# Attention stage: two groups of TensorE products issued as two halves of 64 stationary columns

## The chip, the cores and the metric

The kernel runs on all 8 cores of one Trainium2 chip. Each core runs the same program; only its own slice of result rows differs. The metric is the device time of the slowest core in microseconds (us). The program before was timed three times: 696.74, 697.03 and 698.45 us, median 697.03 us.

## What is computed

The reference is a stack of four layers on `x` (16 batches, 512 rows, 128 features) with one adjacency matrix. Cut to what matters here:

```python
x = x + gnn0(layernorm(x), adj)      # graph attention: softmax over leaky scores, then attention @ Wh
x = x + ffn0(layernorm(x))           # a mamba2 block; its step sizes are dt = softplus(h @ W_in[:, 640:644] + dt_bias)
x = x + gnn1(layernorm(x), adj)      # 8 Euler steps: h + dt*(a*0.5*(adj@h - h) + h@w_eff - h + x0)
x = x + ffn1(layernorm(x))           # 8 experts, mixed by a router
```

The third layer is linear in `adj`, so the kernel works with powers of the scaled adjacency matrix `L`. Each core needs only its own 64 rows of each power. These are kept turned, in `m.RT` (128 partitions, 4 tiles, 9 powers, 64 columns), and power k is made from power k-1 by products with `L`. The kernel makes some of these powers during the attention stage.

## The kernel before

The program is hand-scheduled. Each engine has its own instruction list, and semaphores order them. The stages are setup, attention (some 60 to 213 us), mamba (to 534 us), the ODE layer (to 623 us) and the experts. Between stages there is a barrier of all engines.

In attention TensorE's list for batch b is (main loop from line 618):

- `turn(b, 0)` and `turn(b, 1)` (L574): four transposes each of a tile of attention probabilities into one of two PSUM banks. ScalarE copies bank 0 out (`evacuate`, L671), VectorE copies bank 1 out (L454).
- `step_products(b - 3)` (L601, from b = 3 on): four products of the normalized rows `m.HT` (128 x 128, the stationary operand) with four weight columns (the moving operand), into `b_turn[:, 4t:4t+4]`. VectorE adds the bias in `keep_dt` (L509, `dt_raw`), which stands behind its copy L454 in VectorE's list.
- In the six batches 4, 5, 7, 8, 10 and 11 (`OWN_HALVES`; called own batches below), after a wait for that `dt_raw`: `own_rows(i)` (L611), half of one power. Two result tiles t, each the sum over s of four products with 128 x 128 of `L` stationary and 64 columns moving, into `b_turn[:, 256 + 64t : ...]`. ScalarE copies them out in `keep_own` (L686).
- `mix(b, 0)` (L583; it waits for ScalarE's copy `probs_t0`), `turn(b, 2)`, `mix(b, 1)`, `transposes(b + 3)` (L554), `turn(b, 3)`, `mix(b, 2)`, `project(b + 3)` (L561, L566), `transposes2(b - 2)` (L595; it waits for VectorE's `h2_ready`), `mix(b, 3)`.

After batch 15 three more rounds finish the pipeline. They hold only `step_products` of batches 13, 14, 15 and `transposes2` of 14 and 15. The last `keep_dt` ends the stage.

An fp32 product shows in the trace as two weight loads (PEld) and two matmuls (PE); such a pair of one load and one matmul is called a record below. So `step_products` is 8 records and `own_rows` 16.

Two places elsewhere use 64 stationary columns already. In the ODE layer, L1712 (`own_rows` of that stage) is 8 records into PSUM partitions 0 to 63, then 8 into partitions 64 to 127, and both once more, with 512 moving columns. L1684 is 18 records, all into partitions 0 to 63, with one moving column.

Of the kernel before, what the change touches and what calls it, by code (L numbers as in the profile page):

```python
# [22 lines left out]
P = 128  # L23
B, N, D = 16, 512, 128
OWN = N // CORES
T = N // P
# [5 lines left out]
HEADS, HD, STATE, INNER, TAPS = 4, 64, 64, 256, 4  # L32
# [8 lines left out]
def wait(eng, sem, value):  # L41

    if value > 0:
        eng.wait_ge(sem, value)
# [286 lines left out]
def attention(nc, m, IN):  # L331
# [7 lines left out]
    with ExitStack() as stack:  # L339
# [19 lines left out]
        b_turn, = mem.banks("gat_b_turn", 1)  # L359
# [8 lines left out]
        def own_half(i):  # L368
            return i // 2 + 2, i % 2


        def h2(b):
            return H2 if b < B - 1 else H[b % 2]

        def bank2(b):
            return b_turn if b < B - 1 else b_pt[0]

        with nc.Block() as block:

            @block.sync  # L380
            def _(sp):
                load_later(sp, m, IN)
# [163 lines left out]
            @block.tensor  # L546
            def _(pe):
                def transposes(b):
                    wait(pe, S("ht_ready"), b)
                    wait(pe, S("dt_raw"), b - 5)  # L550
                    wait(pe, S("own_copied"), sum(k <= b - 3 for k in OWN_HALVES))
                    for t in range(T):
                        pe.wait_ge(S("h_ready"), b * T + t + 1)
                        mm = pe.transpose(b_turn[:, t * P:(t + 1) * P], H[b % 2][:, t, :], m.IDENT[:, :])  # L554
                    mm.then_inc(S("h_turned"), 1)

                def project(b):
                    u = b % 2
                    pe.wait_ge(S("ht_ready"), b + 1)
                    wait(pe, S("masked"), b * T)  # L560
                    pe.matmul(b_s2[:, :], m.WA2B[:, :], HTS[u][:, :], start=True, stop=True).then_inc(S("s2_ready"), 1)  # L561
                    wait(pe, S("wh_ready0"), b)
                    wait(pe, S("wh_ready1"), b)
                    for t in range(T):
                        at = 130 * (t % 2)
                        mm = pe.matmul(b_wh[t // 2][:, at:at + 129], HTS[u][:, t * P:(t + 1) * P], m.WEXT[:, :],  # L566
                                       start=True, stop=True)
                    mm.then_inc(S("wh_product"), 1)

                def turn(b, t):  # L570
                    pe.wait_ge(S("exped"), b * T + t + 1)
                    wait(pe, S(f"probs_t{t % 2}"), b * 2 + t // 2)
                    for s in range(T):
                        mm = pe.transpose(b_pt[t % 2][:, s * P:(s + 1) * P], PS[b % 2][:, t, s * P:(s + 1) * P], m.IDENT[:, :])  # L574
                    mm.then_inc(S("probs_turned"), 1)

                def mix(b, t):
                    u = b % 2
                    pe.wait_ge(S(f"probs_t{t % 2}"), b * 2 + t // 2 + 1)
                    if t == 0:  # L580
                        wait(pe, S("x1"), (b - 1) * T)
                    for s in range(T):
                        mm = pe.matmul(b_o[u][:, t * P:(t + 1) * P], PT[t % 2][:, s, :], WH[b % RING][:, s, 0:128],  # L583
                                       start=(s == 0), stop=(s == T - 1))
                    mm.then_inc(S("mixed"), 1)

                def transposes2(b):

                    if b < B - 1:
                        pe.wait_ge(S("ht_ready"), min(b + 6, B))  # L590
                        wait(pe, S("dt_raw"), b)
                        wait(pe, S("own_copied"), sum(k <= b + 2 for k in OWN_HALVES))
                    for t in range(T):
                        pe.wait_ge(S("h2_ready"), b * T + t + 1)
                        mm = pe.transpose(bank2(b)[:, t * P:(t + 1) * P], h2(b)[:, t, :], m.IDENT[:, :])  # L595
                    mm.then_inc(S("h2_turned"), 1)

                def step_products(b):
                    pe.wait_ge(S("ht2_ready"), b + 1)
                    for t in range(T):  # L600
                        mm = pe.matmul(bank2(b)[:, HEADS * t:HEADS * t + HEADS], m.HT[:, b * N + t * P:b * N + (t + 1) * P],  # L601
                                       m.WIN[:, 640:644], start=True, stop=True)
                    mm.then_inc(S("dt_product"), 1)

                def own_rows(i):

                    k, half = own_half(i)
                    wait(pe, S("own_copied"), 2 * (k - 2))
                    for t in (2 * half, 2 * half + 1):
                        for s in range(T):  # L610
                            mm = pe.matmul(b_turn[:, 256 + t * OWN:256 + (t + 1) * OWN], m.L[:, s, t * P:(t + 1) * P],  # L611
                                           m.RT[:, s, k - 1, :], start=(s == 0), stop=(s == T - 1))
                    mm.then_inc(S("own_product"), 1)

                for b in range(3):
                    transposes(b)
                    project(b)
                for b in range(B + 3):
                    if b < B:
                        turn(b, 0)  # L620
                        turn(b, 1)
                    if 3 <= b:
                        step_products(b - 3)
                    if b in OWN_HALVES:
                        pe.wait_ge(S("dt_raw"), b - 2)
                        own_rows(OWN_HALVES[b])
                    if b < B:
                        mix(b, 0)
                        turn(b, 2)
                        mix(b, 1)  # L630
                    if b + 3 < B:
                        transposes(b + 3)
                    if b < B:
                        turn(b, 3)
                        mix(b, 2)
                    if b + 3 < B:
                        project(b + 3)
                    if 2 <= b <= B + 1:
                        transposes2(b - 2)
                    if b < B:  # L640
                        mix(b, 3)
# [1539 lines left out]
```

## Time and profile before

| | |
|---|---|
| median of three runs | 697.03 us |
| profiled execution, its own time | 697.41 us |
| its span on the slowest core (core 2) | 695.6 us |
| spans of the eight cores | 687.4 to 695.6 us |
| busy share of the span: PE, PEld, VectorE, ScalarE, GpSimd | 88%, 76%, 78%, 66%, 57% |
| mean granted TensorE clock, core 2 | 0.947 of full speed |

The profiled execution took 0.4 us more than the median. Busy time counts an engine as busy while any of its instructions is in flight. Matmuls overlap their successors, so the mean time of one matmul is longer than the distance between two starts. A row with "xN" covers N instructions: its first number is the start of the first, its second the time until the last one ended.

### The profile page before, as it was taken

How to read it: one execution, taken by the hardware profiler on the slowest of the kernel's cores; microseconds unless marked ns; L12 is line 12 of the kernel's file. 1: busy time of each engine (PE TensorE's matmuls, PEld its weight loads, DVE VectorE, ACT ScalarE, POOL GpSimd, SP SyncE). 2: the span in 40 equal slices, each digit the busy share in tenths (PEclk: the TensorE clock that was granted, in tenths of full speed). 3: DMA queues.
4: the chain of work that ended last, by engine and by line, in shares of the span. 5: the costliest groups of instructions: out<-in, count | busy, mean ns of one | idle time of the engine just before them, and what ended most of it. 6: DMA issues, size and time to landing. Idle time of an engine off the chain costs nothing. (4 is left out here: it accounts for less than half of the span.)

```text
span 695.6 us, 13808 instructions; the slowest of 8 cores (687.4 to 695.6 us)
## 1 busy us (share of the span) xinstructions
PE 612.1 (88%) x3959; PEld 527.8 (76%) x3959; DVE 545.0 (78%) x1566; ACT 461.1 (66%) x944; POOL 396.9 (57%) x553
## 2 busy tenths in 40 slices
PE   3569999999976789999999999999997979987885
PEld 3358899989875678888888888888885657875663
DVE  4347988795876578999999999999987667624995
ACT  1089778878835678888888888888873223305761
POOL 3522644642241267798888888888897543312542
PEclk9989999999986699999999999999999999998996
DMA  7630000000000000000000000000000000000001
GB/s 193 164 102 1 1 1 1 2 1 2 1 1 13 16 10 11 11 11 11 11 12 11 11 11 11 10 4 10 11 9 2 1 0 1 1 0 1 1 1 30
DMA packets 21290, 12.24 MB, mean 18 GB/s; under 512 B 5048, under 2 KB 19360, under 8 KB 21216
## 3 DMA queue, kind: packets, MB, share of 16 engines
q1 hardware_dynamic: 19584, 11.10, 6.3%
q8 instruction: 33, 0.54, 0.3%
q10 hardware_dynamic: 1632, 0.27, 0.2%
q14 instruction: 41, 0.34, 0.2%
HBM read 8.47 MB, written 0.79 MB: 13 GB/s over the span
## 5 line engine op out<-in xcount | busy, mean ns | idle before, releaser
L1248 DVE SCALAR_TENSOR_TENSOR mb_conv<-mb_b_proj,conv_w,mb_conv 128x511 f32<-128x511 f32 (+1 forms) x141 | 104.2, 743 | 7.2 <-ACT mb_conv L1039 4.6
L583 PE MATMUL gat_b_o<-gat_wh,gat_probs_t 128*128 128x128 f32 x512 | 72.1, 285 | 4.8 <-ACT gat_probs_t L671 4.2
L1200 POOL TENSOR_TENSOR mb_y_gated<-mb_y,mb_z 128x256 f32<-128x256 f32 x64 | 53.3, 833 | 34.6 <-DVE mb_y L1303 34.6
L928 PEld LDWEIGHTS mb_b_y<-mb_xdt,mb_seg_exp 128*128 128x128 f32 x512 | 67.9, 193 | 3.4
L583 PEld LDWEIGHTS gat_b_o<-gat_wh,gat_probs_t 128*128 128x128 f32 x512 | 65.4, 200 | 6.2 <-ACT gat_probs_t L671 6.1
L928 PE MATMUL mb_b_y<-mb_xdt,mb_seg_exp 128*128 128x64 f32 x512 | 64.6, 269 | 0.0
L1260 DVE TENSOR_TENSOR mb_seg_exp<-mb_seg_exp,mb_xh 128x512 f32<-128x512 f32 x64 | 55.9, 873 | 5.9 <-ACT mb_seg_exp L1072 5.9
L1179 POOL TENSOR_TENSOR mb_xdt<-mb_xh,dt 128x256 f32<-128x256 f32 x64 | 41.1, 642 | 24.6 <-ACT mb_xh L1084 17.3
L1183 POOL TENSOR_TENSOR mb_xd<-mb_xh,d_wide 128x256 f32<-128x256 f32 x64 | 52.0, 813 | 0.0
L1072 ACT ACTIVATE mb_seg_exp<-mb_b_seg 128x512 f32<-128x512 f32 x64 | 38.3, 599 | 18.6 <-PE mb_b_seg L893 17.8
L656 ACT ACTIVATE gat_leaky<-gat_masked,gat_wh 128x512 f32<-128x512 f32 x64 | 45.5, 716 | 2.1
L1855 POOL TENSOR_TENSOR ex_hw<-ex_r,router_wide 128x512 f32<-128x512 f32 x16 | 25.5, 1599 | 36.0 <-ACT ex_r L1967 22.2
L665 ACT ACTIVATE gat_probs<-gat_leaky,gat_exp_bias 128x512 f32<-128x512 f32 x64 | 45.5, 714 | 0.0
L1770 ACT ACTIVATE ode_z_turned<-ode_b_z 128x512 f32<-128x512 f32 x16 | 9.6, 597 | 53.8 <-PE ode_b_z L91 53.8
L434 DVE CUSTOM_DVE_ANT_0 gat_masked<-gat_b_s,neg_mask 128x512 f32<-128x512 f32 x64 | 40.2, 685 | 5.2 <-PE gat_b_s L561 5.2
L1207 POOL TENSOR_TENSOR mb_rms<-mb_rms,minus_half 128x1 f32<-128x1 f32 x64 | 38.0, 594 | 9.8 <-ACT mb_square L1098 9.7
L390 POOL TENSOR_TENSOR rstd<-rstd,minus_half 128x4 f32<-128x4 f32 x10 | 10.5, 1046 | 53.1 <-DVE rstd L478 53.1
L948 PE MATMUL mb_b_yt<-mamba_w_out_lin,mb_yt 128*128 128x128 f32 x240 | 39.2, 286 | 1.6 <-ACT mb_yt L1089 1.6
L398 POOL TENSOR_SCALAR gat_h<-X,minus_mean,rstd 128x128 f32<-128x128 f32 x64 | 27.7, 447 | 19.9 <-PE gat_b_turn L554 15.0
L405 POOL TENSOR_TENSOR X<-X,b_lin_wide 128x512 f32<-128x512 f32 x16 | 20.3, 1271 | 31.0 <-DVE mamba_h L504 30.0
L1039 ACT ACTIVATE mb_conv<-mb_b_proj,conv_b,conv_w 128x512 f32<-128x512 f32 x47 | 36.5, 777 | 1.0 <-PE mb_b_proj L91 1.0
L454 DVE COPY gat_probs_t<-gat_b_pt 128x512 f32<-128x512 f32 x16 | 11.1, 692 | 33.1 <-PE gat_b_pt L574 33.1
(340 smaller groups left out, 2000.7 us busy)
## 6 DMA issues: line engine op xcount, KB each, us to landing
X<-in_x SPq DMA_DIRECT2D x16, 256.0 KB, 7.1
mb_ct<-mb_xbc SPq DMA_DIRECT2D x16, 128.0 KB, 2.2
seg_rows_in<-cum_rows SPq DMA_DIRECT2D x128, 2.0 KB
adj<-in_adj SPq DMA_DIRECT2D x4, 256.0 KB, 4.7
w<-in_L_ffn_W SPq DMA_DIRECT2D x2, 512.0 KB
seg_rows_in<-cum_rows SPq DMA_DIRECT2D x64, 4.0 KB
w<-in_L_ffn_Wo SPq DMA_DIRECT2D x1, 512.0 KB
out<-ex_out SPq DMA_DIRECT2D x2, 256.0 KB, 2.3
```

What stands on the lines that cost most here:

```text
L434: dve.tensor_tensor_reduce(ZM[u][:, t, :], b_s2[:, :], m.NEGM[:, t, :], 1.0, 3 * NEG, ALU.add, ALU.max, TOP[u][:, t:t + 1]).then_inc(S("ma ...
L583: mm = pe.matmul(b_o[u][:, t * P:(t + 1) * P], PT[t % 2][:, s, :], WH[b % RING][:, s, 0:128], start=(s == 0), stop=(s == T - 1))
L656: act.activation(V[:, t, :], ZM[u][:, t, :], ACT.Prelu, bias=WH[b % RING][:, t, 128:129], alpha=LEAK)\
L665: act.activation(PS[u][:, t, :], V[:, t, :], ACT.Exp, bias=BIAS[u][:, 1, t:t + 1], accum_out=SUM[b % RING][:, t:t + 1]).then_inc(S("exped" ...
L928: mm = pe.matmul(bank[:, HD * h:HD * h + HD], ES[q % 4][:, h, :], XDT[q % 2][:, HD * h:HD * h + HD], start=True, stop=True)
L948: mm = pe.matmul(yt_bank(q)[:, 256:384], YT[q % 2][:, g, :], m.WF[:, g, :], start=(g == 0), stop=(g == 1))
L1072: act.activation(ES[q % 4][:, :, :], b_seg[:, :].rearrange("p (h l) -> p h l", h=HEADS), ACT.Exp)\
L1179: pool.tensor_tensor(heads(XDT[k][:, :]), xh, over_heads(m.DTS, q), ALU.mult).then_inc(S("x_scaled"), 1)
L1183: pool.tensor_tensor(heads(XD[q % 3][:, :]), xh, m.DH[:, :].unsqueeze(2).broadcast_to([P, HEADS, HD]), ALU.mult).then_inc(S("x_scaled"), 2 ...
L1200: pool.tensor_tensor(YG[q % 2][:, 0:INNER], Y[q % 2][:, :], ZS[b % 2][:, c, :], ALU.mult).then_inc(S("y_ready"), 1)
L1248: op = dve.scalar_tensor_tensor(out=dst, in0=bank_of(b, k)[:, 0:N - back], scalar=m.CW[:, g, 3 - back:4 - back], in1=dst, op0=ALU.mult, op ...
L1260: dve.tensor_tensor(es, es, XH[q % 3][:, 320:448].unsqueeze(1).broadcast_to([P, HEADS, P]), ALU.mult).then_inc(S("m_ready"), 1)
```

## The change

Each product of the two groups is issued as two products. The first takes stationary columns 0 to 63 and writes PSUM partitions 0 to 63; the second takes columns 64 to 127 and writes partitions 64 to 127. Moving operands, results, semaphores and the rest of the order are as before. In `step_products` the halves alternate within each t. In `own_rows` all four s of the first half come before the four of the second.

```diff
                 def step_products(b):
                     pe.wait_ge(S("ht2_ready"), b + 1)
                     for t in range(T):
-                        mm = pe.matmul(bank2(b)[:, HEADS * t:HEADS * t + HEADS], m.HT[:, b * N + t * P:b * N + (t + 1) * P],
-                                       m.WIN[:, 640:644], start=True, stop=True)
+                        for half in range(2):
+                            at = b * N + t * P + 64 * half
+                            mm = pe.matmul(bank2(b)[64 * half:64 * half + 64, HEADS * t:HEADS * t + HEADS],
+                                           m.HT[:, at:at + 64], m.WIN[:, 640:644], start=True, stop=True)
                     mm.then_inc(S("dt_product"), 1)
 
                 def own_rows(i):
...
                     for t in (2 * half, 2 * half + 1):
-                        for s in range(T):
-                            mm = pe.matmul(b_turn[:, 256 + t * OWN:256 + (t + 1) * OWN], m.L[:, s, t * P:(t + 1) * P],
-                                           m.RT[:, s, k - 1, :], start=(s == 0), stop=(s == T - 1))
+                        for side in range(2):
+                            at = t * P + 64 * side
+                            for s in range(T):
+                                mm = pe.matmul(b_turn[64 * side:64 * side + 64, 256 + t * OWN:256 + (t + 1) * OWN],
+                                               m.L[:, s, at:at + 64], m.RT[:, s, k - 1, :], start=(s == 0), stop=(s == T - 1))
                     mm.then_inc(S("own_product"), 1)
```

`step_products` becomes 16 records and `own_rows` 32.

## Rows read from the trace of the kernel before

**Rows 1.** The list of cores: span, mean granted clock; the slowest core.

```profile
core 2: 695.6 us, clock 0.947
```

**Rows 2.** Busy time by stretch, core 2: from PE, PEld, DVE, ACT, POOL to PEclk.

```profile
116.33:127.39 11.06, 10.79 (x91) 10.23 (x91) 8.89 (x42) 8.67 (x21) 6.54 (x11) 1.00 0.01 3
105.37:115.11 9.74, 9.57 (x76) 8.55 (x75) 8.92 (x41) 8.27 (x19) 3.94 (x7) 1.00 0.01 2
148.19:160.88 12.69, 12.42 (x90) 11.86 (x91) 8.92 (x42) 8.66 (x21) 6.53 (x11) 0.87 0.01 2
```

**Rows 3.** VectorE's waits, 86 to 205 us: total, times, longest.

```profile
DVE gat_probs_t L454 <- PE gat_b_pt L574: 19.7, 11, 3.5
```

**Rows 4.** The two changed lines: durations min/median/max in ns, first and last start.

```profile
L601 PE MATMUL gat_b_turn<-mamba_in_w,mamba_HT x120: 172/253/373, 73.5 to 208.9; 128*128 128x4 f32 x120
...
L611 PEld LDWEIGHTS gat_b_turn<-own_rows_turned,L x96: 186/192/192, 84.5 to 162.5; 128*128 128x128 f32 x96
L611 PE MATMUL gat_b_turn<-own_rows_turned,L x96: 275/275/323, 84.5 to 162.6; 128*128 128x64 f32 x96
```

**Rows 5.** Timeline of TensorE in own batch 8, with weight loads.

```profile
126.17 0.95 PE L601 MATMUL gat_b_turn<-mamba_in_w,mamba_HT 128*128 128x4 f32 x8
...
127.39 1.86 PEld L611 LDWEIGHTS gat_b_turn<-own_rows_turned,L 128*128 128x128 f32 x16 [0.35 <-DVE dt_raw L509]
129.17 0.30 PEld L583 LDWEIGHTS gat_b_o<-gat_wh,gat_probs_t 128*128 128x128 f32 x2
```

**Rows 6.** Timeline of TensorE and ScalarE in batch 9, without own rows.

```profile
137.22 0.95 PE L601 MATMUL gat_b_turn<-mamba_in_w,mamba_HT 128*128 128x4 f32 x8
...
137.70 0.58 ACT L671 ACTIVATE gat_probs_t<-gat_b_pt 128x512 f32<-128x512 f32 x1
...
138.32 0.19 PEld L583 LDWEIGHTS gat_b_o<-gat_wh,gat_probs_t 128*128 128x128 f32 x1 [0.24 <-ACT gat_probs_t L671]
```

**Rows 7.** Timeline of VectorE in own batch 8.

```profile
126.37 0.69 DVE L454 COPY gat_probs_t<-gat_b_pt 128x512 f32<-128x512 f32 x1 [1.86 <-PE gat_b_pt L574]
127.16 0.17 DVE L509 TENSOR_TENSOR dt_raw<-gat_b_turn,dt_bias_wide 128x16 f32<-128x16 f32 x1
```

**Rows 8.** Timeline around L1684: 128 columns, then 64, then 128.

```profile
584.95 0.39 PE L91 MATMUL ode_b_z<-ode_rt_high,ode_hs_low 128*128 128x512 f32 x1
585.27 1.21 PE L1684 MATMUL ode_b_chain<-ones,ode_rt_tile_sums 128*64 128x1 f32 x18
...
585.26 1.12 PEld L1684 LDWEIGHTS ode_b_chain<-ones,ode_rt_tile_sums 128*64 128x64 f32 x18 [0.35 <-issue]
586.40 0.19 PEld L89 LDWEIGHTS ode_b_z<-ode_rt_high,ode_hs_high 128*128 128x128 f32 x1
```

**Rows 9.** L1712: busy time by stretch (PE, PEld, PEclk), and two loads of its timeline.

```profile
536.20:539.60 3.40, 3.32 (x4) 0.98 (x5) 0.51 0.01 2
539.60:541.40 1.80, 1.80 (x10) 0.72 (x9) 1.00 0.00 0
...
544.90:546.70 1.80, 1.80 (x6) 0.41 (x3) 1.00 0.00 0
...
539.62 0.14 PEld L1712 LDWEIGHTS ode_b_x<-X,own_rows_turned 128*64 128x64 f32 x2 [0.53 <-issue]
```

**Rows 10.** Stretches as in rows 2: core 2, core 5, then core 2 again.

```profile
75.00:165.00 90.00, 88.03 (x708) 82.14 (x708) 75.16 (x344) 70.89 (x156) 43.04 (x67) 0.98 0.01 2
...
75.00:165.00 90.00, 88.04 (x690) 81.92 (x689) 73.82 (x343) 68.88 (x151) 44.30 (x66) 0.96 0.01 2
...
150.40:153.80 3.40, 3.40 (x18) 3.40 (x17) 3.30 (x19) 1.30 (x3) 0.03 (x1) 0.50 0.00 0
```

**Rows 11.** Timeline of TensorE at the end of the attention stage.

```profile
207.42 1.87 PE L601 MATMUL gat_b_turn<-mamba_in_w,mamba_HT 128*128 128x4 f32 x8 [0.69 <-ACT mamba_HT L681]
209.15 1.09 PE L595 MATMUL gat_b_pt<-ident,gat_h 128*128 128x128 f32 x4
210.93 1.87 PE L601 MATMUL gat_b_pt<-mamba_in_w,mamba_HT 128*128 128x4 f32 x8 [0.69 <-ACT mamba_HT L681]
```

## The prediction

> **What bounds the kernel now.** I read the list of cores first, for the core that sets the time [rows 1]. Then I cut the attention stage of that core into batches, from one start of own rows to the next. An own batch takes 11.06 us with TensorE busy 10.79 of it, a batch without own rows 9.74 us with 9.57 busy; VectorE is busy 8.9 us in either, ScalarE 8.7 and 8.3 [rows 2]. VectorE's largest wait is for TensorE's transposes, 19.7 us in eleven waits of about 1.9 us [rows 3, 7]. So in an own batch TensorE sets the pace and the others have slack. In a batch without own rows VectorE's slack is only 0.8 us. The timelines then say what ends each wait on TensorE.
>
> In an own batch the order is: 8 records of step products, a wait of 0.35 us for `dt_raw`, 16 records of own rows, the mix [rows 5]. The last record of step products starts 0.25 us before 127.12 (0.25 us is the length of one, rows 4), VectorE takes `dt_raw` at 127.16, the own rows' first load starts at 127.39, the mix's first at 129.17: 1.78 us of own rows. Nothing is idle there but the 0.35 us.
>
> In a batch without own rows the mix's load is ended by ScalarE's copy L671, which starts at 137.70 and lasts 0.58; the load follows at 138.32, 0.15 us after the last step product ended [rows 6]. The step products lie in the shadow of that copy.
>
> **What sets the cost of a record.** The moving side is small in both groups (4 and 64 columns). Sixteen loads of 128 columns take 1.86 us with the last one 0.19 long: 1.67 / 15 = 0.111 us a record [rows 4, 5]. Eighteen loads of 64 columns take 1.12 us with the last 0.14 long: 0.98 / 17 = 0.058 us a record [rows 8]. So a record costs its weight load, and half the columns cost just over half. Issued one behind the other, two halves cost 0.116 us for 0.111 before. Whether the change gains hangs on one thing: do the two halves run at the same time?
>
> L1712 is the one place where both halves of the array are used. Alone and at full clock such a record takes about 0.43 us: at its end, 544.9 to 546.7, six records touch 1.80 us. In 539.6 to 541.4 ten touch the same length, and two loads, both at 539.62, fall within 0.14 us, the length of one [rows 9]. So loads and matmuls of the two halves do run side by side there. The row of the cold start also gives the limit: for 3.4 us only four records are there, though the other half's records stood in the list behind the eighth. They come in with about the fifth. TensorE looks about three records past the one that waits. At the end the second half's last four run alone. For two times 8 + 8 records that makes 16 + 4 = 20 slots.
>
> **The change part by part.**
>
> *Switching widths.* The last matmul before L1684 starts at 584.95 and would end at 585.34; the first load of 64 columns starts at 585.26. The last of L1684 starts at 585.27 + 1.21 - 0.20 = 586.28 and ends at 586.48; the next load of 128 columns starts at 586.40 [rows 8]. Either way the new load starts 0.08 us before the end of the old matmul. Without a switch it starts as the matmul starts. In front of the step products the last transpose (0.27 us long, started 0.11 before 126.17, so 126.06) thus holds the first load until 126.25; behind the own rows the mix's load comes 0.13 us after the last matmul's start.
>
> *Step products of an own batch, halves side by side.* Halves alternate every two records, well within the three. Eight slots of 0.058 are 0.47: the last starts at about 126.72 and ends at 126.92, against 127.12. VectorE is in its copy L454 until about 127.0 (126.37 + 0.69, and it starts the next a little before the end) [rows 7]. So `dt_raw` comes 0.15 us earlier, and the own rows with it; the bounds are 0.10 and 0.20.
>
> *Own rows.* 20 x 0.058 = 1.16, plus 0.13 for the switch: 1.29 us for 1.78. Saved 0.48 us. The copy L671 that the mix needs started 1.5 us before the mix in batch 9 and does so in own batches relative to the transposes, so it is done by 127.3; the mix follows TensorE. ScalarE's `keep_own` comes earlier too, and the bank it frees is asked for later than that.
>
> An own batch saves 0.15 + 0.48 = 0.63 us and lasts 10.4 us, still above the 9.74 us at which VectorE's work shows. Six of them: 3.8 us.
>
> *Step products of the ten batches without own rows.* They would end 0.2 us earlier, behind the copy L671 anyway: nothing. Without this cover each would be worth 0.2 us.
>
> *The end of the stage.* Step products of batches 14 and 15 stand in the chain: ScalarE, 8 records, transposes, ScalarE, 8 records, `dt_raw` [rows 11]. The clock is at its lower level, and 8 records take 1.87 us with a last one of 0.35, that is 0.21 apart. Eight slots of 0.11 instead leave some 1.1 to 1.2 us, with a switch to pay behind the first: 0.65 us saved each, 1.3 us together. Lower bound 0.4 each, upper 0.8.
>
> *The clock.* Core 2 has one stretch at half clock in its batches, 150.4 to 153.8, with 18 matmuls in 3.4 us [rows 10]. The batch that holds it takes 12.69 us against 11.06: 1.63 us [rows 2]. It begins 2.2 us behind the start of own rows. A mean clock of 0.98 over 90 us is one such stretch, 0.96 is two (core 5) [rows 10]. In the eight cores there are ten in 48 own batches, each 1.8 to 2.3 us after own rows began, and none elsewhere in those 90 us. What runs before it is always the same: step products with 4 moving columns, the wait, own rows with 64, about 3.0 us in which the array is little used. Side by side that is 2.3 us, and more work in it. I take it that the slow stretch goes: 1.6 us. Kept, it is 0.
>
> **Sum.** 3.8 + 1.3 + 1.6 = 6.7 us. Against the profiled execution's own time, 697.4 - 6.7 = 690.7; that execution was 0.4 above the median, so 690.3 us. Later stages start behind a barrier and are not touched, so the gain carries over.
>
> **A floor for issuing.** In L1684 a load or a matmul starts every 0.029 us (0.058 for both), and L1712 never asks for more than one in 0.1 us [rows 8, 9]. So no row shows that four instructions can start in 0.058 us.
>
> The Trainium skill (TensorE: Matmul & The Clock Gate, Wait — 56ns, not 53.3ns?) says that matmuls don't start closer than about 25 ns, however small. Were that a floor over loads and matmuls of both halves together, 64 of them would be 1.6 us, an estimate from that page, and own rows would gain next to nothing. The Trainium skill (TensorEngine Tiling (Array Packing), Instruction Overhead) also warns against taking the tiling from a dimension that is small already. No run here shows either at this rate; both speak for the second rival.
>
> **The rivals.**
>
> *The halves run side by side, the slow clock stretch stays.* Only the length of the idle-looking part changed, and its cause may be the wait. 690.3 + 1.6 = 691.9 us. Chance 0.17.
>
> *Issuing or something like it binds in between.* From the sides above: break-even for an own batch is where 14 steps (step products) and 30 steps (own rows) give back the two switches: 44 p = 2.13 us, p = 0.048 us a record, where side by side gives 0.03 to 0.036 and one behind the other 0.058. At p near 0.045 an own batch saves 0.1 us, 0.8 in all, and the end of the stage 0.4: about 696 us. For it: the unknown rate. Against it: the two loads at 539.62 within 0.14 us. The same time would come if the gain in own batches went into a wait for VectorE one batch later, whose slack is small in rows 2. Chance 0.15, half of it faster by over 0.3%.
>
> *One behind the other, the slower side.* Every record 0.058 us after the last. Step products: first load 126.25, 16 x 0.058 = 0.93, end 127.38 against 127.12: 0.26 later. Own rows: 32 x 0.058 + 0.13 = 1.99, 0.21 more. An own batch costs 0.47, six 2.8 us. The other ten: step products would end the array's work at about 138.36 against 138.32, 0.4 us together. End of stage 0.2. The little-used stretch grows from 3.0 to 3.5 us, and one more slow stretch costs 1.6. Sum 5.0: 702.0 us, 703.6 with two more. It decides from p = 0.048 on. For it: halves of L1712 had 512 moving columns, these 4 and 64. Chance 0.19.
>
> **How the numbers follow.** Forecast 0.47 at 690.3 us (688.5 to 691.5 by the bounds of the parts). With the rivals 0.17, 0.15 and 0.19 that leaves 0.02. The range is 688.3 to 697.0: it takes in the first two rivals and leaves out the last. A change of this kernel under 0.3% (2.1 us) can't be told from none. Faster by over 0.3%: 0.47 + 0.17 + 0.08 = 0.72; within 0.3%: 0.08; slower: 0.20.
>
> **What would show it.** In the profile after, 32 loads of own rows within about 1.2 us rather than 1.9 show the overlap; own batches of 10.4 us show that nothing took the gain; `dt_raw` at most 0.2 us earlier shows VectorE's copy as the next limit. Batches without own rows stay at 9.74 us. The two step products of the end last about 1.2 us. The clock column for 75 to 165 us reads 1.00 on core 2. What would make the prediction wrong: starts 0.058 us apart over both halves, switches dearer than 0.1 to 0.2 us, or slow stretches that appear in other batches.

## Result and the profile after

| comparison with the kernel before | time, us | beside it, before | ratio and its 95% interval |
|---|---|---|---|
| after, 4 runs | 690.99 (689.53 to 692.16) | 697.74 | 0.9895 (0.9876 to 0.9915) |
| after, once more, 6 runs | 690.61 | 697.82 | 0.9894 (0.9873 to 0.9915) |

690.3 us was forecast, 6.7 us less than before; measured are 6.75 and 7.2 us less. The profiled execution took 690.53 us. Its slowest core is core 3; before it was core 2 [rows 1].

```profile
core 3: 688.8 us, clock 0.954
```

All of the gain lies in the attention stage. From the first step products to the first product of the mamba stage it lasts 142.4 us on core 2 before and 135.1 us on core 3 after, 7.3 us less. What follows lasts 479.7 and 479.0 us on these two cores, and 478.2 and 478.7 us in the mean of all eight. From core to core it varies from 473.7 to 479.7 us before and from 477.0 to 479.3 after.

Busy time by stretch, core 3 after (length, then PE, PEld, DVE, ACT, POOL, each with its number of instructions, then the granted clock). The stretches run from one start of step products or own rows to the next: an own batch, a batch without own rows, and the 90 us of rows 10.

```profile
115.81:126.36 10.55, 10.25 (x115) 9.45 (x115) 8.79 (x42) 8.57 (x21) 6.25 (x11) 1.00 0.01 3
95.71:105.26 9.55, 9.55 (x98) 8.90 (x98) 8.00 (x39) 7.58 (x19) 4.25 (x7) 1.00 0.01 3
75.00:165.00 90.00, 87.08 (x913) 79.36 (x910) 77.82 (x360) 74.43 (x166) 46.39 (x71) 1.00 0.01 2
```

These answer to [rows 2, 10]: 11.06 us became 10.55, 9.74 became 9.55, and the mean clock 0.98 became 1.00. It reads 1.00 on all eight cores. The other batches follow from the starts of step products one behind the other:

| | us |
|---|---|
| before | 9.74 11.06 11.05 9.75 11.06 11.05 9.74 12.69 11.05 9.15 8.85 6.96 5.78 5.97 3.51 5.00 |
| after | 9.55 10.55 10.55 9.55 10.55 10.55 9.55 10.55 10.54 9.15 8.62 6.96 5.64 5.87 2.75 4.17 |

Five own batches lost 0.51 each. The sixth lost 2.14, which is 0.51 and the slow clock stretch, 1.6. Three batches without own rows lost 0.19 each. Three later ones lost 0.23, 0.14 and 0.10, and the last two 0.76 and 0.83. Sum: 3.1 + 1.6 + 1.0 + 1.6 = 7.3 us.

TensorE's weight loads and matmuls in own batch 8, core 3 after (start, length until the last one ended; the counterpart of rows 5). The last row is the answer for matmuls in 126.6 to 126.7 alone.

```profile
125.42 0.55 PEld L603 LDWEIGHTS gat_b_turn<-mamba_in_w,mamba_HT 128*64 128x64 f32 x16 [0.17 <-issue]
126.36 1.40 PEld L615 LDWEIGHTS gat_b_turn<-own_rows_turned,L 128*64 128x64 f32 x32 [0.39 <-DVE dt_raw L509]
127.83 0.30 PEld L583 LDWEIGHTS gat_b_o<-gat_wh,gat_probs_t 128*128 128x128 f32 x2
...
125.42 0.64 PE L603 MATMUL gat_b_turn<-mamba_in_w,mamba_HT 128*64 128x4 f32 x16
...
126.36 0.56 PE L615 MATMUL gat_b_turn<-own_rows_turned,L 128*64 128x64 f32 x7 [0.30 <-DVE dt_raw L509]
```

The sixteen loads of step products take 0.55 us. They come in pairs 6 or 7 ns apart, a pair every 0.058 us: eight slots, as the prediction had it. Own rows run from 126.36 to the mix's load at 127.83, 1.47 us for 1.78. The loads of that stretch, cut into lengths of 0.29 us (busy time, number of loads that touch it, clock), show why it is not 1.29.

```profile
126.35:126.64 0.29, 0.28 (x5) 1.00 0.00 0
126.64:126.93 0.29, 0.29 (x11) 1.00 0.00 0
126.93:127.21 0.28, 0.28 (x10) 1.00 0.00 0
127.21:127.50 0.29, 0.29 (x10) 1.00 0.00 0
127.50:127.82 0.32, 0.26 (x5) 1.00 0.21 51
```

Here A stands for the half of columns 0 to 63 and B for the other. A load is 0.138 us long and the next starts after 0.058, so a stretch also counts two or three that began before it. In the first there are five loads one behind the other: half A alone. In the next, half B runs beside A's last three (6 of B and 3 of A start there, and 2 began before). The list holds eight records of A, eight of B, eight of A, eight of B. The first load of each later block starts 1 to 2 ns behind the sixth load of the block ahead. The first matmuls of the four blocks start at 126.357, 126.644, 126.932 and 127.219, five slots apart. The last block then runs alone from its fourth record on, and its last matmul starts at 127.676. That makes 15 + 8 = 23 slots, and 23 x 0.058 + 0.13 = 1.46 us.

VectorE in own batch 8 after, the counterpart of rows 7:

```profile
125.53 0.69 DVE L454 COPY gat_probs_t<-gat_b_pt 128x512 f32<-128x512 f32 x1 [1.54 <-PE gat_b_pt L574]
126.14 0.16 DVE L509 TENSOR_TENSOR dt_raw<-gat_b_turn,dt_bias_wide 128x16 f32<-128x16 f32 x1
```

L509 starts 0.61 us after L454; in rows 7 it was 0.79. It is 0.18 earlier, and L454 is now what it stands behind.

The same 0.18 us come through in a batch without own rows, where the prediction had put them at nothing. What holds that batch is found behind the mix: TensorE's `transposes2` (L595) needs VectorE's normalization L504. VectorE and weight loads around it, first before (core 2), then after (core 3), batch 9:

```profile
138.21 0.17 DVE L509 TENSOR_TENSOR dt_raw<-gat_b_turn,dt_bias_wide 128x16 f32<-128x16 f32 x1
...
143.87 1.11 DVE L504 TENSOR_SCALAR mamba_h<-X,mean_var,rstd 128x128 f32<-128x128 f32 x4
144.33 0.84 PEld L595 LDWEIGHTS gat_b_turn<-ident,mamba_h 128*128 128x128 f32 x4 [0.19 <-issue]
```

```profile
136.69 0.17 DVE L509 TENSOR_TENSOR dt_raw<-gat_b_turn,dt_bias_wide 128x16 f32<-128x16 f32 x1
...
142.32 1.12 DVE L504 TENSOR_SCALAR mamba_h<-X,mean_var,rstd 128x128 f32<-128x128 f32 x4
142.78 0.84 PEld L595 LDWEIGHTS gat_b_turn<-ident,mamba_h 128*128 128x128 f32 x4
```

In both, L595 follows L504's start by 0.46 us, and L504 follows L509 by 5.65 us (143.87 - 138.21 and 142.32 - 136.69). VectorE works without a wait from L454 to L504, so its list sets this part, and L509 is an early link of it. The mix still starts where ScalarE's copy lets it, 1.21 us after the start of the last transpose in both kernels. VectorE's list doesn't pass through that wait.

The end of the stage after, TensorE, the counterpart of rows 11:

```profile
202.86 1.02 PE L603 MATMUL gat_b_turn<-mamba_in_w,mamba_HT 128*64 128x4 f32 x16 [0.69 <-ACT mamba_HT L685]
203.81 1.12 PE L595 MATMUL gat_b_pt<-ident,gat_h 128*128 128x128 f32 x4
205.61 1.02 PE L603 MATMUL gat_b_pt<-mamba_in_w,mamba_HT 128*64 128x4 f32 x16 [0.69 <-ACT mamba_HT L685]
```

1.02 us each for 1.87, of which 0.76 and 0.83 us arrive in the distances above.

### The profile page after: what moved, and what is told of

Its sections match the earlier page's. It is cut to its first block and busy times, and to the rows that moved or that the text cites. A ratio compares the mean times of both kernels' runs of the same rounds, so it can differ in the third digit from the quotient of the medians.

```text
span 688.8 us, 14256 instructions; the slowest of 8 cores (682.4 to 688.8 us)
## 1 busy us (share of the span) xinstructions
PE 601.8 (87%) x4183; PEld 514.0 (75%) x4183; DVE 544.1 (79%) x1566; ACT 460.7 (67%) x944; POOL 396.3 (58%) x553
## 5 line engine op out<-in xcount | busy, mean ns | idle before, releaser
L932 PEld LDWEIGHTS mb_b_y<-mb_xdt,mb_seg_exp 128*128 128x128 f32 x512 | 67.4, 192 | 3.4
L932 PE MATMUL mb_b_y<-mb_xdt,mb_seg_exp 128*128 128x64 f32 x512 | 64.0, 268 | 0.0
L574 PE MATMUL gat_b_pt<-ident,gat_probs 128*128 128x128 f32 x256 | 36.6, 277 | 0.0
```

What stands on the lines that cost most here:

```text
L932: mm = pe.matmul(bank[:, HD * h:HD * h + HD], ES[q % 4][:, h, :], XDT[q % 2][:, HD * h:HD * h + HD], start=True, stop=True)
```

## Experiments

### One part at a time

`e1_step_only` has the change's `step_products` and the `own_rows` of before; `e2_own_only` has the reverse.

```diff
# e1_step_only, own_rows as before:
+ for s in range(T):
+     mm = pe.matmul(b_turn[:, 256 + t * OWN:256 + (t + 1) * OWN], m.L[:, s, t * P:(t + 1) * P], m.RT[:, s, k - 1, :], ...)
# e2_own_only, step_products as before:
+ mm = pe.matmul(bank2(b)[:, HEADS * t:HEADS * t + HEADS], m.HT[:, b * N + t * P:b * N + (t + 1) * P], m.WIN[:, 640:644], ...)
```

> Only the step products are divided; own rows stay at full width. Theory (halves side by side): dt_raw comes 0.18 us earlier in own batches and in the batches that wait for VectorE, the last two step products give 1.6 us: 6 x 0.18 + 4 x 0.2 + 1.7 = 3.6 us less than before. Own rows keep 1.78 us. If the slow clock stretches come from the length of the little-used part, which only shrinks from 3.0 to 2.8 us, most cores keep theirs (mean clock 0.98 in the batches): about 693.6 against 697.2 us, ratio 0.995. Rival (the gain is mostly the clock, and any change of this part removes the slow stretch): about 692 us.

> Only own rows are divided, in the order of the change; step products stay at full width. Theory: own rows take 1.47 us for 1.78, six times 0.31 = 1.9 us less; batches without own rows stay at 9.74 us, the end of the stage at 3.5 and 5.0 us. The little-used part shrinks from 3.0 to 2.7 us. If the slow stretch goes with it, another 1.6 us: 693.7 us; if it stays, 695.3 us. Rival (clock is all): the same 1.6 us here and in the run with step products alone.

Measured: e1 691.06 us, ratio 0.9901 (0.9881 to 0.9921); e2 694.29 us, ratio 0.9939 (0.992 to 0.9959), beside 698.8 us. The stage is the cleaner measure: 137.0 us in e1 and 138.9 in e2, against 142.4 before and 135.1 after. Own batches last 10.86 and 10.74 us, others 9.55 and 9.74. From 11.06 that is 0.20 by the step products and 0.32 by the own rows; together 0.52, and the change has 0.51. So the parts add up, and the 0.19 of the other batches belongs to the step products alone. In e1 the theory had kept the slow clock stretches (693.6 us) and missed; the rival, that any change of this part removes them (692 us), held.

TensorE in an own batch of e1 (core 2), then of e2 (core 7):

```profile
128.93 0.64 PE L603 MATMUL gat_b_turn<-mamba_in_w,mamba_HT 128*64 128x4 f32 x16
129.86 2.00 PE L613 MATMUL gat_b_turn<-own_rows_turned,L 128*128 128x64 f32 x16 [0.30 <-DVE dt_raw L509]
```

```profile
114.75 0.95 PE L601 MATMUL gat_b_turn<-mamba_in_w,mamba_HT 128*128 128x4 f32 x8
115.97 1.54 PE L613 MATMUL gat_b_turn<-own_rows_turned,L 128*64 128x64 f32 x32 [0.27 <-DVE dt_raw L509]
```

Neither kernel has a slow clock stretch in the 90 us, on any core. Either part alone removes all of them, so the 1.6 us count once: 5.4 + 3.5 - 1.6 = 7.3.

### The order of the halves

In `e3_own_alternating` the halves of own rows alternate at each s; the rest is the kernel after.

```diff
-    for side in range(2):
-        at = t * P + 64 * side
-        for s in range(T):
+    for s in range(T):
+        for side in range(2):
+            at = t * P + 64 * side
```

> As the change, but in own rows the two halves alternate for each s instead of four s of one half and then four of the other. Theory (TensorE looks only two to three records past a waiting one, so blocks of eight records of one half leave the other half of the array idle): own rows need 16 slots of 0.058 us for 23, that is 0.93 + 0.15 = 1.08 us for 1.47. Own batches 10.15 us for 10.55; six times 0.39 = 2.3 us less than the change, 688.7 us, ratio to before 0.986. Rival (at this rate issuing or reading two streams of 64 columns binds, so the 1.47 us are not the order's): own rows stay at 1.4 us or more and the time at 691 us.

> The changed kernel once more, on the same chip as the three that follow, to compare them with it. The stage takes 135.1 us for 142.4 from the first step products to the first matmul of the mamba stage; ratio to before 0.9895.

> The change with own rows' halves alternating, once more. If the order alone is worth the 2.3 us that the stage shows (132.8 for 135.1 us), the ratio to before is 0.986 and lies 0.003 below that of the change measured beside it. If the 2.3 us are given back by later stages, both ratios are the same.

Measured: 688.62 us, ratio 0.9855 (0.983 to 0.9879), and once more 688.63, ratio 0.9862 (0.9838 to 0.9887), beside the change's 0.9894. Loads in an own batch of e3, core 3, and the same by lengths of 0.29 us:

```profile
115.86 1.01 PEld L615 LDWEIGHTS gat_b_turn<-own_rows_turned,L 128*64 128x64 f32 x32 [0.39 <-DVE dt_raw L509]
```

```profile
115.86:116.15 0.29, 0.29 (x10) 1.00 0.00 0
116.15:116.44 0.29, 0.29 (x14) 1.00 0.28 56
116.44:116.73 0.29, 0.29 (x14) 1.00 0.00 0
116.73:117.00 0.27, 0.15 (x6) 1.00 0.00 0
```

Pairs from the first load on, 16 slots for 23, and the last matmul starts 0.93 us after the first for 1.32. An own batch takes 10.16 us. Six times 0.39 is 2.3 us, and the medians differ by 2.0 to 2.4. So the 7 slots more of the change come from the order of the list: how many records of a half TensorE starts before it comes to the other half.

### Halves without overlap

`e4_same_half` has the same number and size of records as the change, but all write PSUM partitions 0 to 63; partitions 64 to 127 of the results are left out. If the gain is that two halves run side by side, it must go. `e5_step_same_half` does it to the step products alone and `e6_own_same_half` to the own rows alone, each with the other group as before. Later products read what is left out, so the values in the array differ from those of the other kernels; that the values play no part in the time or the clock isn't shown.

```diff
-    bank2(b)[64 * half:64 * half + 64, HEADS * t:HEADS * t + HEADS]
+    bank2(b)[0:64, 16 * half + HEADS * t:16 * half + HEADS * t + HEADS]
...
-    b_turn[64 * side:64 * side + 64, 256 + t * OWN:256 + (t + 1) * OWN]
+    b_turn[0:64, 256 + to * OWN:256 + (to + 1) * OWN]        # to = (t + 2 * side) % T
```

> As the change, but the second half of every product writes partitions 0 to 63 too, into columns that nobody reads, so that both halves use the same half of the array; partitions 64 to 127 of the step sizes and powers are left out of the computation. Theory (the gain is the overlap of the two halves): records 0.058 us apart one behind the other; step products 0.93 us, own rows 1.86 + 0.15 = 2.0 us for 1.78, own batches 11.5 us, slow clock stretches as before or more: 700 to 703 us, slower than before. Rival (narrow loads are cheaper in themselves, or the shorter last matmul pays): at or under the time before.

> The clock. Only the step products are issued as two, and both halves use partitions 0 to 63, one behind the other (partitions 64 to 127 of the step sizes are left out of the computation); own rows stay at full width. The part between the last full transposes and the mix grows from 3.0 to 3.4 us, own rows as sparse as before (64 moving columns per 0.111 us). Theory A (sparse own rows at full width behind an idle part let the clock fall, whenever the whole part is long enough): slow stretches in the batches come back, one or more on most cores, mean clock 0.98 there. Theory B (any issue in narrow loads keeps the clock up): none on any core. Own batches without a slow stretch 11.3 us.

> The other half of the same question: step products as before the change, own rows issued as two with both halves on partitions 0 to 63, one behind the other, so 64 moving columns per 0.058 us (partitions 64 to 127 of the powers are left out of the computation). The part is 3.2 us long, longer than before. Theory A: its denser half keeps the clock up, no slow stretch. Rival (length alone decides): slow stretches on most cores. Own batches without one 11.26 us.

Measured: e4 701.31 us, ratio 1.0038 (1.0021 to 1.0055). Own batches last 11.51 us, 0.45 more than before, where the rival on the slower side had 0.47; the batches without own rows last 9.98. The first own-rows matmul of a batch and the last start 1.857 us apart: 0.107 us to the second, then 30 steps of 0.058. TensorE in an own batch of e4, core 1:

```profile
115.82 1.09 PE L603 MATMUL gat_b_turn<-mamba_in_w,mamba_HT 128*64 128x4 f32 x16
117.18 2.08 PE L616 MATMUL gat_b_turn<-own_rows_turned,L 128*64 128x64 f32 x32 [0.27 <-DVE dt_raw L509]
```

No two records start together. Narrow loads alone lose: the stage lasts 144.3 to 144.8 us for 142.4. What pays in the batches is that the halves run at the same time.

The clock is where e4 differed from what was expected, slow stretches as before or more. The little-used part of its batches is the longest of all (1.09 us, the wait, 2.08 us), and no batch of any core has a slow stretch. The mean clock over 75 to 165 us in e4 (core 1), in e5 (core 4, with its slow stretch behind it) and in e6 (core 2):

```profile
75.00:165.00 90.00, 87.69 (x852) 80.18 (x851) 73.82 (x339) 69.56 (x153) 42.25 (x65) 1.00 0.01 2
```

```profile
75.00:165.00 90.00, 87.96 (x746) 80.94 (x744) 71.56 (x329) 68.51 (x151) 43.85 (x69) 0.96 0.01 2
120.40:123.80 3.40, 3.40 (x18) 3.40 (x18) 3.30 (x21) 1.44 (x3) 0.00 (x0) 0.50 0.02 5
```

```profile
75.00:165.00 90.00, 87.88 (x804) 81.50 (x803) 75.17 (x341) 71.86 (x158) 44.75 (x69) 1.00 0.01 2
```

| kernel | step products | own rows | slow stretches in 48 own batches |
|---|---|---|---|
| before | 128 columns, 0.95 us | 128 columns, 0.111 us a record | 10 |
| e1 | halves side by side, 0.64 | 128 columns | 0 |
| e5 | one half, 1.09 | 128 columns | 14 |
| e2 | 128 columns, 0.95 | halves side by side | 0 |
| e6 | 128 columns, 0.95 | one half, 0.058 us a record | 0 |
| e4 | one half, 1.09 | one half, 0.058 us a record | 0 |
| after | halves side by side, 0.64 | halves side by side | 0 |

Each count is of one profiled execution on eight cores. The change profiled again, and e3 and e7 to e10, have none either.

e5 took 700.29 us in its one run beside 698.5, e6 697.83. The stage of e6 lasts 142.1 us, 0.3 less than before, although its own rows take longer: the slow stretch goes without any overlap of halves. In e5 a batch with a slow stretch takes 12.93 us for 11.29. With own rows at full width, stretches come back when the step products are longer and go when they are shorter. With own rows whose records are 0.058 us apart or side by side there are none, even where the part lasts longer than before.

### How many instructions can start

`e8_quarters` divides both groups into four parts of 32 columns, alternating.

```diff
-    for half in range(2):     # columns and partitions 64 * half to 64 * half + 64
+    for part in range(4):     # columns and partitions 32 * part to 32 * part + 32
```

> Both groups in four parts of 32 columns, alternating. Theory (the quarters of the array run side by side as the halves do, and a record costs the longer of its load and its matmul): step products 8 slots of about 0.03 us, 0.25 us; own rows stay at 16 slots of 0.058 us, 0.93 us, since 64 moving columns cost 0.053 us. Rival (a floor for issuing somewhere above 4 ns an instruction, which two halves did not reach): step products as long as with halves, 0.47 us or longer, and own rows longer than 0.93 us.

Measured in one run: 684.72 us, and a stage of 130.8 to 131.3 us for e3's 132.3 to 132.8. Loads in an own batch, core 3:

```profile
121.29 0.35 PEld L603 LDWEIGHTS gat_b_turn<-mamba_in_w,mamba_HT 128*32 128x32 f32 x32 [0.17 <-issue]
...
122.22 0.94 PEld L615 LDWEIGHTS gat_b_turn<-own_rows_turned,L 128*32 128x32 f32 x64 [0.59 <-DVE dt_raw L509]
```

Own rows issue 64 loads and 64 matmuls in 0.94 us; within a group of four the starts are 6 to 8 ns apart. Four parts take almost as long as two did, 0.88 us from first to last matmul start for 0.93. The step products, with four moving columns, go on to gain, 0.35 us for 0.55. The loads are the same in both, yet groups of four start 0.032 us apart with 4 moving columns and 0.056 us with 64. So in own rows the moving columns set the pace now, no longer the load.

In an own batch little of this reaches the time, 10.11 us for 10.16: the shorter step products end while VectorE is still in its copy L454, and the wait of the loads for `dt_raw` grows from 0.39 to 0.59 us. Some 1.2 of the 1.5 us lie in the later batches and at the end of the stage, where the last two distances are 2.34 and 3.76 us (core 0) for 2.75 and 4.17.

The second rival's question is settled by this. The Trainium skill (TensorE: Matmul & The Clock Gate, Wait — 56ns, not 53.3ns?) has a least distance of about 25 ns between matmul starts; here it doesn't bind over parts of the array, where 64 matmuls and 64 loads start in 0.88 us. The Trainium skill (TensorEngine Tiling (Array Packing), Instruction Overhead) warns against tiling by a dimension that is small already. The prediction let that speak for the second rival. The dimension divided here is the 128 stationary columns, which are not small, so the warning did not bear on the change; both groups gain, with 4 and with 64 moving columns.

### The same division elsewhere

The mamba stage has products of the same kind, 128 stationary and 64 moving columns (L932, `outputs`). `e7_mamba_outputs` is e3 with these divided into alternating halves. `e9_both_stages` is e8 with them. `e10_all_own_rows` is e9 with the mamba stage's own rows divided too.

```diff
# outputs
-    mm = pe.matmul(bank[:, HD * h:HD * h + HD], ES[q % 4][:, h, :], XDT[q % 2][:, HD * h:HD * h + HD], ...)
+    for side in range(2):
+        mm = pe.matmul(bank[64 * side:64 * side + 64, HD * h:HD * h + HD], ES[q % 4][:, h, 64 * side:64 * side + 64],
+                       XDT[q % 2][:, HD * h:HD * h + HD], ...)
# own_rows of the mamba stage, e10 alone
-    mm = pe.matmul(b_cs[:, INNER:INNER + OWN], m.L[:, s, t * P:(t + 1) * P], m.RT[:, s, k - 1, :], ...)
+    for side in range(2):
+        at = t * P + 64 * side
+        mm = pe.matmul(b_cs[64 * side:64 * side + 64, INNER:INNER + OWN], m.L[:, s, at:at + 64], m.RT[:, s, k - 1, :], ...)
```

> The alternating order of own rows, and in the mamba stage the four products per step with 64 moving columns (the largest group of loads) divided in the same way, halves alternating. Theory: eight records of 0.111 us become eight slots of 0.058; behind matmuls of 256 columns the switch in costs 0.15 and the switch out 0.2 us, so the mix of both is 0.08 us less per step of 64: up to 5 us less than with the order alone, 683 to 688 us, if TensorE is what bounds there. Rival (VectorE, just as busy there, binds, or the 128 switches eat it): 688 to 690 us, no gain.

> Quarters in attention's two groups, halves in the mamba stage's outputs. The stage of attention 130.8 to 131.3 us (2 less than alternating halves), the rest 470 to 472 us as with the outputs divided: 680 us, ratio 0.973. If TensorE is no longer what bounds in one of the two, the sum falls short: 682 us or more.

> As the run before, and the mamba stage's own rows (8 records in each of 16 batches) in alternating halves too. If they are bound by their loads: 0.89 us become 0.47 plus about 0.3 for two switches, 0.1 us a batch, 1 to 2 us in all. Rival (they stand behind a wait for VectorE and before work that waits for VectorE as well): no gain, ratio as in the run before.

| | us | ratio | attention stage | what follows |
|---|---|---|---|---|
| e7 | 682.14 | 0.9758 (0.9736 to 0.978) | 132.3 to 132.8 | 468 to 473 |
| e9 | 676.97 | 0.9706 (0.9681 to 0.973) | 130.8 to 131.3 | 468 to 472 |
| e10 | 680.18 | 0.9747 (0.9721 to 0.9773) | 130.8 to 131.3 | 470 to 473 |

The best kernel is e9, 20.8 us under the kernel before beside it. Of it 680 us and a ratio of 0.973 were expected, the upper end of its interval. The groups of products (matmuls, busy time and mean ns of one, idle time before them), first L932 in e3 and in e7 (there L933), then the mamba stage's own rows in e9 and in e10:

```profile
L932 PE MATMUL mb_b_y<-mb_xdt,mb_seg_exp 128*128 128x64 f32 x512 | 64.5, 269 | 0.0
```

```profile
L933 PE MATMUL mb_b_y<-mb_xdt,mb_seg_exp 128*64 128x64 f32 x1024 | 44.3, 229 | 0.0
```

```profile
L972 PE MATMUL mb_b_cs<-own_rows_turned,L 128*128 128x64 f32 x128 | 17.7, 283 | 6.8 <-DVE mb_state L1288 6.7
```

```profile
L974 PE MATMUL mb_b_cs<-own_rows_turned,L 128*64 128x64 f32 x256 | 11.3, 232 | 6.8 <-DVE mb_state L1290 6.7
```

The outputs give up 20 us of busy time. By the medians 6.5 us of that reach the time (688.63 to 682.14), and the mamba stage, from its first product to the first of the ODE layer, gives up 6.8 in the mean of the cores (319.0 to 312.2): more than the 5 expected.

The own rows of the mamba stage give up 6.4 us, their wait for VectorE stays at 6.7, and the kernel is 3.2 us slower. Only a small part of that lies in the mamba stage. It and what stands behind it, on the slowest cores of e9 (core 4) and of e10 (core 6), with the granted clock behind the five engines:

```profile
205.70:516.70 311.00, 286.88 (x2521) 234.69 (x2522) 283.60 (x630) 258.30 (x536) 255.22 (x363) 0.98 0.05 11
516.70:675.20 158.50, 134.30 (x630) 98.96 (x630) 108.58 (x266) 60.67 (x104) 57.01 (x43) 0.92 0.01 4
```

```profile
207.90:520.20 312.30, 286.99 (x2648) 229.16 (x2649) 286.14 (x629) 259.51 (x536) 250.25 (x363) 0.98 0.05 11
520.20:680.70 160.50, 136.28 (x630) 100.02 (x630) 108.62 (x266) 60.74 (x104) 57.08 (x43) 0.90 0.01 4
```

In the mean of eight cores the mamba stage is 0.7 us longer and the two stages behind it, which the edit doesn't touch, are 1.8 us longer (160.1 for 158.3), with a lower mean clock in the second stretch. So the division gains nothing where the wait for VectorE stands, and in these two traces most of the loss lies in later stages, beside a lower granted clock. Why the clock is lower there isn't shown, nor that it would be so in other executions.

## Why the prediction held, and where it did not

Taking its steps in order:

- **Does anything run side by side?** Yes, as read from two loads of L1712 [rows 9]. e4 against the change shows that the gain in the batches hangs on it: 1.0038 against 0.9895 with the same records. The 1.6 us of the slow clock stretch do not; it is gone in e4 too.
- **Switching widths:** the first load of the step products came 0.20 us after the start of the last transpose (0.19 predicted), the mix's load 0.15 us after the start of the last own-rows matmul (0.13 predicted). In both the new load starts 0.07 us ahead of the old matmul's end, where 0.08 was read from [rows 8]. Right.
- **Step products, 8 slots, `dt_raw` 0.15 us earlier (0.10 to 0.20):** 8 slots, 0.18 us.
- **Own rows, "20 x 0.058 = 1.16, plus 0.13 for the switch: 1.29 us":** the mis-sized term. It took 23 slots and 1.47 us, so 0.31 us saved for 0.48. The prediction let the other half come in behind four records; four slots at each of the three borders and the last block's eight make its 20. It came in behind five, which is one slot more at each border: 3 x 0.058 = 0.17 us. The four were counted from the matmuls of the cold start. The same line of [rows 9] has four matmuls but five loads, (x4) and (x5), and the two loads at 539.62 are the sixth of one half and the first of the other. In L1712 a record is as long as its matmul and the extra load lies under it; own rows are paced by their loads. Six own batches gave 3.1 us for 3.8. e3, in which no block has a border, gives 2.3 us more.
- **"Step products of the ten batches without own rows ... nothing":** wrong, 1.0 us. The mix does wait for ScalarE's copy, as [rows 6] say; that cover was named. But `dt_raw` also stands near the head of VectorE's part of the batch, which ends TensorE's wait at `transposes2`. Three batches gave 0.19 each and three later ones 0.47 together. e1 has them, e2 has not.
- **The copy L671** is said to start 1.5 us before the mix in batch 9; by [rows 6] it is 0.62 us (137.70 to 138.32). Nothing came of it: the mix of an own batch waited for TensorE's own records alone.
- **End of the stage, 1.3 us (0.8 to 1.6):** 1.6 us, the upper bound. The two step products take 1.02 us each for the 1.1 to 1.2 expected.
- **The slow clock stretch, 1.6 us:** it went, and it was worth 1.64. The reason given, that the little-used part becomes shorter, does not stand as put. e6 and e4 are longer and have none. Length seems to count while own rows have full width (e1 none, before 10, e5 14, one execution of each). How closely own rows' records follow each other counts as well. What decides between the two is left open.
- **The rest untouched:** 479.7 and 479.0 us. Inside them two differences of opposite sign partly cancel: the mamba stage lasts 320.3 us on core 2 before and 318.2 on core 3 after, the two stages behind it 159.4 and 160.8.

The sum 3.8 + 1.3 + 1.6 + 0 became 3.1 + 1.6 + 1.6 + 1.0. Two misses of 0.7 and 1.0 us of opposite sign met, and a third of 0.3. That the total lies nearer than its parts is luck.

The rivals: that the slow stretch stays was refuted by the clock of all eight cores. A limit on issuing was refuted by e8. One record behind the other was refuted by the pairs 6 or 7 ns apart, but its price (0.47 us an own batch) was e4's (0.45).

## What to carry to other kernels

Where small fp32 products cost as much as their weight load, put them into two halves of the array and let the halves alternate from one product to the next: in blocks of eight records own rows gave 0.31 us a batch, alternating 0.70. Count a product as covered only when everything that hangs on its result has been followed; here the mix hid it and VectorE's next steps didn't. And expect a gain only where TensorE ends the waits: in the mamba stage's own rows, behind a wait of 6.7 us for VectorE, the same division gave up 6.4 us of busy time and brought none.

## What the runs showed of the hardware

- In alternating order, records of different halves start 6 or 7 ns apart and of different quarters mostly 6 to 8 ns apart, loads and matmuls alike. Records of one half are 0.058 us apart with 64 stationary columns, and 0.111 us with 128. The Trainium skill (TensorEngine Tiling (Array Packing), Key Properties) says that tiles can load weights and multiply in parallel; the trace agrees.
- TensorE starts records of the other half ahead of earlier ones that wait: the first load of each block of eight starts 1 to 2 ns behind the sixth load of the block ahead, 0.287 us in. The Trainium skill (TensorE: Matmul & The Clock Gate, The mechanism) has matmuls start strictly in their order. The measurement differs and decides: with eight records of half A first in the list, seven matmuls touch 126.6 to 126.7, when A alone can have started only six (126.36, then 126.46 to 126.70 every 0.058).
- The clock fell from 2.4 to 1.2 GHz although TensorE had waited only some 0.3 us for `dt_raw` just before. In the slow stretch of e5 it is busy 3.40 us of 3.40 at a granted 0.50, 2.1 us behind the first matmul of own rows. This happened in 10 of 48 own batches before, in 14 with longer step products at full-width own rows, and in none once either group ran side by side or own rows had narrow records one behind the other.
